# Attention and expert layers on one core: new engine orders, normalisation on ScalarE, halves of x from PSUM, expert rows by a transposing DMA

**Profiler page.** One profiled execution on the slowest core, in us unless ns is written; L12 is line 12 of the kernel. 1 busy time (PEld: TensorE's weight loads), 2 busy tenths in 40 slices (PEclk: granted clock), 3 DMA queues, 4 the chain that ended last, 5 costly groups with the idle time before them and its releaser, 6 DMA issues.

```text
span 697.6 us, 15603 instructions
## 1 busy us (share of the span) xinstructions
PE 568.8 (82%) x4647; PEld 467.7 (67%) x4648; DVE 460.9 (66%) x873; ACT 325.4 (47%) x589; POOL 445.5 (64%) x493
## 2 busy tenths in 40 slices
PE   1789878686868697773099999999999999999883
PEld 0368566665666676663078888888888888887662
DVE  6779999999999989845335555555555555545331
ACT  4355727373655646142065554444444444444431
POOL 3033848676767676758416677777777777776632
PEclk9988989797979888885589999999999999999998
DMA  8102323333332334333623333333343433333311
GB/s 246 62 1 61 122 91 114 130 110 125 113 113 92 114 99 115 100 86 118 201 76 46 58 60 60 57 59 61 61 61 61 61 61 50 64 48 47 47 17 23
DMA packets 43053, 57.33 MB, mean 82 GB/s; under 512 B 4226, under 2 KB 37506, under 8 KB 43010
## 3 DMA queue, kind: packets, MB, share of 16 engines
q1 hardware_dynamic: 29716, 38.96, 19.4%
q0 software_dynamic: 13296, 17.83, 15.4%
HBM read 32.10 MB, written 24.68 MB: 81 GB/s over the span
## 4 chain that ended last, share of the span: by engine, by line
PE 52%; DVE 29%; issue 8%; POOL 5%; DMA 2%; ACT 2%; SPq 0%; POOLq 0%; DVEq 0%; ACTq 0%
PE ps L559 28%; PE ps L573 14%; DVE ff L775 4%; DVE ff L751 3%; DVE chosen L824 3%; PE ps L546 2%; PE ps L569 2%; DVE xs L739 2%; POOL dispatched_rows L1043 2%; PE ps L382 2%; DVE sm L800 1%; DVE xn L864 1%; DVE st L727 1%; DVE xr L856 1%; DVE at L785 1%
## 5 line engine op out<-in xcount | busy, mean ns | idle before, releaser
L559 PE MATMUL ps<-xT,wes 128*128 128x256 f16 (+1 forms) x1872 | 203.3, 265 | 1.1 <-issue 0.9
L559 PEld LDWEIGHTS ps<-xT,wes 128*128 x1872 | 172.5, 98 | 24.9 <-issue 2.9
L1126 POOL DMA_INDIRECT out<-x2T,token x71 | 116.7, 1644 | 93.4 <-DVE x2T L1006 76.1
L1043 POOL DMA_INDIRECT dispatched_rows<-rows,dest x64 | 66.1, 1033 | 52.7 <-issue 30.3
L701 ACT ACTIVATE xT<-ps 128x1024 f16<-128x1024 f16 (+1 forms) x39 | 37.0, 948 | 121.1 <-PE ps L546 121.1
L993 DVE TENSOR_SCALAR ff<-ff 128x1024 f32<-128x1024 f32 (+1 forms) x20 | 12.9, 644 | 98.5 <-ACT ff L709 98.5
L993 DVE TENSOR_SCALAR at<-at 128x1024 f32<-128x1024 f32 (+1 forms) x19 | 12.9, 680 | 76.5 <-ACT at L709 76.5
L1054 POOL TENSOR_TENSOR wes<-wst,wes 128x1024 f16<-128x1024 f32 (+1 forms) x24 | 56.5, 2356 | 9.7 <-ACT wes L610 9.4
L573 PE MATMUL ps<-wes,ots 128*128 x432 | 53.4, 273 | 0.0
L707 ACT ACTIVATE kk<-ps,b1s 128x256 f32<-128x256 f32 (+1 forms) x80 | 36.3, 453 | 36.5 <-PE ps L559 34.5
L775 DVE RECIPROCAL ff<-ff 128x512 f32<-128x512 f32 x16 | 52.9, 3341 | 0.1
(11 more groups left out here) (155 smaller groups left out, 1200.7 us busy)
## 6 DMA issues: line engine op xcount, KB each, us to landing
wst<-we SPq DMA_DIRECT2D x24, 512.0 KB, 3.7
rows<-dispatched_rows SPq DMA_DIRECT2D x32, 260.0 KB, 2.7
xs<-x SPq DMA_DIRECT2D x8, 512.0 KB, 3.7
xr<-x SPq DMA_DIRECT2D x8, 512.0 KB, 3.6
out<-xr SPq DMA_DIRECT2D x8, 512.0 KB, 3.2
dispatched_rows<-pads SPq DMA_DIRECT2D x9, 260.0 KB, 3.2
out<-x2T,token POOLq DMA_INDIRECT x71, 3.9
dispatched_rows<-rows,dest POOLq DMA_INDIRECT x64, 3.0
```

Source lines behind the costliest of these rows:

```text
L559: mm = pe.matmul(bank(j)[:, g * RT:g * RT + i.rows], lhs, xTm(i)[:, 2 * c + k, :], start=n == 0, stop=n == len(terms) - 1)
L1043: pool.indirect_dma_start(rows_dram, bass.IndirectOffsetOnAxis(ap=dest[:, z.par, i, c_:c_ + 1], axis=0), rows_i[:, z.par, c_, :], None).th ...
L1126: pool.indirect_dma_start(out, bass.IndirectOffsetOnAxis(ap=token[:, z.slot, s:s + 1], axis=0), y_of(z)[:, s], None, compute_op=ALU.add).t ...
```

**Old kernel.**

| | before |
|---|---|
| median of 3 runs | 702.38 us |
| the profiled execution's own time | 699.41 us |
| its span in the profile | 697.6 us |
| mean granted TensorE clock | 0.913 of full speed |
| busy over the span: TensorE, VectorE, ScalarE, GpSimd | 568.8, 460.9, 325.4, 445.5 us |
| 351 to 495 us (tiles): TensorE, VectorE, ScalarE, GpSimd busy | 144.00, 73.46, 72.99, 94.81 of 144.00 us |
| plain load of 256 rows of a tile, issue to landing (median) | 2.7 us |
| indirect DMA that adds 128 rows to the output, issue to landing (median) | 3.9 us |
| 128x1024 subtraction on VectorE in the tiles (line 1000) | 1.22 to 1.23 us |

**Reference program.**

```python
# x: 8 sequences x 512 tokens x 256, fp32; 2 heads of 128; 8 experts, 512 wide, top 2
x = x + attention(layernorm(x))
    # q = silu(x Wq'); f = sigmoid(x Wk'); k = 1 - f; decay = sigmoid(f); v = x Wv'
    # per head: S = decay[:, None] * S + k[:, None] * v[None, :];  o = q S   (token by token)
    # out = rmsnorm(o) Wo'
x = x + experts(layernorm(x))
    # gate = x Wg; two largest, softmax of the two
    # h = swiglu(W1[e] x + b1[e]); y = W2[e] h + b2[e]; weighted sum of the two
```

**Change tried.** On VectorE, both normalisations go to ScalarE (with a shift that GpSimd computes), the copies ahead of the scan and behind it go away, and the casts of the chosen experts go away. The input x is transposed once, in fp32, instead of as two fp16 halves; the halves are cut behind the transposes, from PSUM, the high one by ScalarE and the low one by VectorE, where GpSimd did the low one before. The orders of TensorE, ScalarE, VectorE and GpSimd in an iteration are new; VectorE's and TensorE's state step of a sequence moves to the next iteration. In the tiles TensorE's transposes and ScalarE's copy of them are gone: a transposing DMA on SyncE's queue writes the rows already transposed, and a second small DMA brings the token numbers and weights, which GpSimd had copied out. The diff is cut to its core.

```diff
...
             def tile_in(j, c):
                 i = Tile(j, c)
-                wait_apart(sp, ("tx_done", i.upto(1, -3)),
-                               ("meta_ready", i.upto(2, -6)))
+                wait_apart(sp, ("g1_done", i.upto(FJ, -3 * FJ)),
+                               ("added", i.upto_parts(16, 4)))
                 row = sp.value_load(roff[0:1, bass.ds(i.n, 1)], min_val=0, max_val=SPARE)
-                sp.dma_start(row_buffer(rows_i, i), rows_dram[bass.ds(row, i.rows), :].rearrange("(s p) n -> p s n", p=P)).then_inc(xg_in[i.slot], 16)
+                sp.dma_start_transpose(xTm(i), rows16_dram[bass.ds(row, i.rows), 0:2 * D]).then_inc(xg_in[i.slot], 16)
+                sp.dma_start(meta(i, I32), rows_dram[bass.ds(row, i.rows), D:D + 4].rearrange("(s p) n -> p s n", p=P)).then_inc(xm_in[i.slot], 16)
...
-            def transposed_x(b, part):
+            def transposed_x(b):
                 wait(pe, "xT_ready", b.upto(2, 0))
                 wait(pe, "x2_ready", b.upto(C, -C))
-                wait(pe, ("xh_ready", "xl_ready")[part], b.upto(1))
+                wait(pe, "xn_ready", b.upto(C))
                 for k in range(KD):
                     for c in range(C):
-                        mm = pe.transpose(bank16(part)[:, k * L + c * P:k * L + (c + 1) * P],
-                                          xhl[:, part, c, k * P:(k + 1) * P], identh)
+                        mm = pe.transpose(bank(k)[:, chunk(c)], xs[:, b.par, c, k * P:(k + 1) * P], ident)
                 mm.then_inc(S["t1_done"], 1)
...
                 if p:
                     project_heads(a, 1, "kp_done")
+                if m:
+                    states(b)
                 if r:
                     transposed_x2(z, last=not p)
                 if p:
                     project_heads(a, 0, "qp_done")
-                if r and p:
+                if m:
+                    outputs(b)
+                if r:
                     gates(z, last=not m)
                 if m:
-                    outputs(b)
-                if r and not p:
-                    gates(z, last=not m)
-                if r and not last:
-                    ranks(z)
-                if m:
                     squares(b)
-                    mixed(b, last=not p)
-                if r and last:
-                    ranks(z)
                 if p:
                     project_v(a)
+                if m:
+                    mixed(b, last=not p)
+                if r:
+                    ranks(z)
+                if n:
+                    transposed_x(a1)
                 if p:
-                    scores(a)
-                    keys(a)
-                if n:
-                    transposed_x(a1, 0)
-                    transposed_x(a1, 1)
-                if p:
-                    states(a)
+                    for h in range(NH):
+                        keys(a, h)
+                        scores(a, h)
...
-            def tile_transposed(i):
-
-                wait(pe, xg_in[i.slot], i.turn * 16 + 16)
-                wait(pe, "xtc_ready", i.upto(1, -1))
-                for part in range(2):
-                    for k in range(KD):
-                        for s in range(i.parts):
-                            mm = pe.transpose(bank16(4 + i.par)[:, (2 * part + k) * i.rows + s * P:(2 * part + k) * i.rows + (s + 1) * P],
-                                              row_buffer(rows, i)[:, s, part * D + k * P:part * D + (k + 1) * P], identh)
-                mm.then_inc(S["tx_done"], 1)
-
             def up(i, e):
-                pe.wait_ge(S["xtc_ready"], i.upto(1))
+                pe.wait_ge(xg_in[i.slot], i.turn * 16 + 16)
...
+            def normalise1(a):
+                act.wait_ge(S["rstd1"], a.upto(2))
+                for c in range(C):
+                    act.activation(xs[:, a.par, c], xs[:, a.par, c], ACT.Identity, bias=sh1[:, c:c + 1], scale=rs1[:, c:c + 1])\
+                        .then_inc(S["xn_ready"], 1)
+
+            def normalise2(b):
+                act.wait_ge(S["rstd2"], b.upto(2))
+                wait(act, "x2t_done", b.upto(KD, 0))
+                wait(act, "rowlo_ready", b.upto(1, 0))
+                for c in range(C):
+                    act.activation(xn2[:, c], xr[:, c], ACT.Identity, bias=sh2[:, c:c + 1], scale=rs2[:, c:c + 1])\
+                        .then_inc(S["xn2_ready"], 1)
+
+            def high_half(a):
+                act.wait_ge(S["t1_done"], a.upto(1))
                 wait(act, "vp_done", a.upto(2, 0))
-                act.activation(xT[:, part], bank16(part).rearrange("p (k t) -> p k t", t=L), ACT.Copy)\
-                    .then_inc(S["xT_ready"], 1)
+                act.activation(xT[:, 0], ps[:, 0:KD, :], ACT.Copy).then_inc(S["xT_ready"], 1)
...
+                    act.wait_ge(S["sig_k"], a.upto(2 * NH, NH))
+                    act.activation(starts(resets), starts(ff), ACT.Sigmoid).then_inc(S["dec_ready"], 1)
+                    act.activation(rest(dd), rest(ff), ACT.Sigmoid).then_inc(S["dec_ready"], 1)
+                    wait(act, "a_done", a.upto(NH, 0))
+                    wait(act, "kt_done", a.upto(NH, 0))
+                    for h in range(NH):
                         act.activation(kk[:, h], bank(2 + h), ACT.Sigmoid, scale=-1 / (SX * SW)).then_inc(S["sig_k"], 1)
-                if p:
-                    act.wait_ge(S["sig_k"], a.upto(2 * NH))
-                    act.activation(ff[:], ff[:], ACT.Sigmoid).then_inc(S["dec_ready"], 1)
...
+                if n:
+                    normalise1(a1)
...
+            def scan(a):
+
+                dve.wait_ge(S["dec_ready"], a.upto(2))
+                dve.tensor_tensor_scan(ff[:], dd[:], resets[:], 0.0, ALU.mult, ALU.add).then_inc(S["scan_done"], 1)
...
+            def low_half(a):
+                dve.wait_ge(S["xT_ready"], a.upto(2, 1))
+                dve.tensor_tensor(xT[:, 1], ps[:, 0:KD, :], xT[:, 0], ALU.subtract).then_inc(S["xT_ready"], 1)
...
-                step(dve.tensor_copy(chosen[:].rearrange("p i c -> p c i"), lidx[:, :, 0:2]))
-                experts = const("eidx").unsqueeze(1).unsqueeze(1).broadcast_to((P, 2, C, E))
-                step(dve.tensor_tensor(onehot[:], experts, chosen[:].unsqueeze(3).broadcast_to((P, 2, C, E)), ALU.is_equal))
+                experts = const("eidx").unsqueeze(1).broadcast_to((P, C, E))
+                for i in range(2):
+                    step(dve.tensor_tensor(onehot[:, i], experts, lidx[:, :, i:i + 1].broadcast_to((P, C, E)), ALU.is_equal), hold=i == 1)
...
-                last = m and not p
+                if m:
+                    states(b)
                 if p:
-                    decays(a)
-                if r:
-                    route_a(z)
-                if p:
+                    scan(a)
                     queries(a)
-                if r and not last:
-                    route_b(z)
-                if p:
-                    dve.wait_ge(S["qt_ready"], a.upto(1))
+                    middles(a)
+                    scaled_queries(a)
                     inverse_decays(a, 0)
                 if m:
                     dve.wait_ge(S["ss_done"], b.upto(1))
                     dve.tensor_scalar(ssv[:], bank(4)[:, 0:C], 1 / D, EPS_RMS, ALU.mult, ALU.add).then_inc(S["ssv_ready"], 1)
                 if p:
                     inverse_decays(a, 1)
+                if r:
+                    route_a(z)
+                if m:
+                    residual(b)
+                    dve.wait_ge(S["x2_ready"], b.upto(C))
+                    wait(dve, "rstd2", b.upto(2, 0))
+                    row_stats(b, xr, st2, mv2, "ln2_stats", "ln2_mv")
+                if r:
+                    route_b(z)
                 if n:
-                    normalise1(a1)
-                if m:
-                    residual(b)
+                    low_half(a1)
                 if p:
                     masks(a)
-                if m:
-                    dve.wait_ge(S["x2_ready"], b.upto(C))
-                    row_stats(b, xr, st2, mv2, "ln2_stats", "ln2_mv")
                 if t:
                     stats1(a2)
-                if r and last:
-                    route_b(z)
-                if m:
-                    normalise2(b)
-                if p:
-                    states(a)
...
+                if m:
+                    low_parts(0)
+                    root_mean_square()
+                if r:
+                    low_rows()
+                if p:
+                    divided_keys(0)
+                    divided_keys(1)
+                if m:
+                    rstd(b, mv2, "ln2_var", rs2, sh2, "rstd2", "ln2_mv", "xn2_ready")
+                    low_parts(1)
+                if r:
                     wait_apart(pool, ("route_b", z.upto(ROUTE_B)), ("rowlo_ready", z.upto(1)), ("tok_ready", z.upto(1)))
                     dispatch(0)
+                if m:
+                    low_parts(2)
+                if r:
                     dispatch(1)
-
```

(198 more changed lines are left out.)

89 lines of the change are left out of this document (34 added, 55 removed).

**Predicted.** VectorE was taken to limit the attention iterations (35.53 of 36.95 us) and TensorE, never idle, the tiles. 702 - 20 (iterations) - 18 (tiles) = 664 us, range 638 to 692.

**Effect.** Faster: a run takes 6.1% less time than it did.

Four runs of the changed kernel took 659.24 to 661.73 us, median 660.9 us; the kernel before took 703.0 us in four. The ratio is 0.9394, with a 95% interval of 0.9356 to 0.9432: 42 us less. The forecast was 664 us, 38 less.

A forecast was written before the change was run, and what follows sets the result against it.

The forecast's parts named there:

- the drain: Stretch between the attention iterations and the expert tiles: forecast to stay about even.
- The tiles: Expert tiles, TensorE never idle: period from 8.94 to 8.44 us without transposes, about 18 us saved.
- the 0.50 us: Expert part: time by which TensorE's transposes push the next layer back, taken as saved in each of 32 full tiles.
- The opposing case: Expert part: transposing row load, also waiting for an earlier scatter, takes 9 us; kernel ends near 740 us; chance of slower 0.11.
- The iterations: Attention part: each of seven falls from 36.95 to about 34 us, 3 us saved each, some 20 us.
- waits in its order: Attention part: VectorE waits for squares and residual, the next key projection for x's low half; chain about 34 us.
- the cast of the chosen experts: Attention part: VectorE operation counted as 4.6 us of work removed, of 11.4 us together.
- The copy of the middles: Attention part: VectorE operation counted as 1.9 us of work removed, of 11.4 us together.

**Why the prediction was right, and where it was not.**

**The main cause.** The kernel got faster because its attention iterations, which VectorE's order sets, lost VectorE's two normalisations, and because its tiles lost TensorE's transposes. With both normalisations put back on VectorE and all else changed, the kernel took 679.69 us, 18.8 more than the 660.9 of the changed kernel. With the tile part of the change alone it took 683.87 us, 20.1 less than the 703.99 of the kernel before. What is left between those two kernels, 4.2 us, is what the new orders, the split from PSUM and the missing copies and casts are worth together, with both normalisations on VectorE. The traces put 24.6 us of the gain in seven iterations, 14.5 us in the tiles and 0.9 us in the drain between them; why the tile part alone was timed at 20.1 us less stays open.

**The tiles: the mechanism was right, a little too large.** The forecast was that TensorE is never idle there, that a tile of 8.94 us falls to 8.44 without its transposes, and that this is worth 18 us. The period measured 8.49 us, so 0.45 us a tile, 12.7 us from the third full tile to the last; the half tiles gave 2.1 us more, the start took a little back, and the stage as a whole gave 14.5 us in the trace. The mis-sized term is the 0.50 us, read from the starts of two weight loads.

**The opposing case did not come.** The fear was that the transposing load lands too late, as it now also waits for the scatter of four tiles before: it had about 5 us by that reading, and at 9 us the kernel was to end near 740 us. It landed in 3.2 us and had 3.5 us to spare. The Trainium skill (Advanced Engine Details and Errata, X-Bar Transpose) calls transposing loads as fast as regular ones; here it was 3.2 us for 256 rows of 1,024 bytes against 2.7 us for the plain load of 260 KB in the kernel before, so 0.5 us slower.

**The iterations: the length was right, the reason was not.** The forecast was 34 us, for the reason that VectorE's work falls to about 26 us (35.53 less 11.4 plus 1.2, which is 25.3) and that waits in its order, for the squares, the residual and the low half of x, fill it up. The iteration measured 33.7 us. But in the stretch that was read VectorE was shown busy for 32.23 of 33.82 us. The step that failed is the one that counted the cast of the chosen experts as 4.6 us of work that the change takes off. It was a wait of VectorE for GpSimd, and the change handed it to the next operation in line: the sum of the one-hots went from 0.18 to 5.41 us, and both end within 0.05 us of the end of an unbroken row of GpSimd operations. Two runs show it. With the casts alone taken out of the kernel before, the comparison behind them took 4.7 us instead of 0.22 and the kernel was 4 us faster; the four long casts hold 18 us. With that sum replaced in the changed kernel by a comparison that reads the logits in PSUM, it took 0.18 us, an iteration 29.86 us and the kernel 647.0 us, 13.9 less. The copy of the middles, booked as 1.9 us of work, looks like another wait (it ends 0.03 us after a GpSimd subtraction, and takes 0.17 us in three of eight sequences), but no run was made for it. So the change left on the table what the forecast had booked as gained. Without the wait in the sum, 5.2 us, VectorE's busy time was 27.0 us, near the forecast; what filled the iteration up was that wait and 1.6 us of idle time, not some 8 us of waits in order. Two errors nearly cancelled, the work that stayed as a wait and the in-order waits that were guessed in its place, and that the length came out is in part luck.

The Trainium skill (SBUF — State Buffer, Who interferes with whom) says that a VectorE instruction with two inputs in SBUF contends with a GpSimd instruction that reads SBUF, and that one with at most one such input, outside the modes that use both ports, does not. By that, the sum (two inputs in SBUF) waits and the comparison with PSUM does not, and the runs agree: 5.41 and 0.18 us. The cast, and the first normalisation once it was back on VectorE, have one tensor input and were held up too (4.60 us, and 4.74 us for the first of four operations); whether they ran in such a mode no run here shows.

**The sum.** The forecast took 3 us from each of seven iterations, some 20 us, and held the drain even. The drain was, to 0.9 us. The seven iterations gave 1.5 to 5.2 us each, 24.6 us together, and the 4.6 us that the forecast had too few there made up for the tiles' 3.5 us too many.

**What to carry to other kernels.**

A tiny VectorE operation that the profile shows busy for microseconds may be a wait, as the cast and the sum were here. Look in the timeline at what GpSimd does until it ends, and don't book its time as saved when you remove the operation: here the wait passed to a comparison and a sum with two inputs in SBUF, and to a normalisation with one, while a comparison that reads an input from PSUM went through. Work that ScalarE did beside it was a real gain on a VectorE that was full, and a load that transposes on its way was worth TensorE's transposes once it landed ahead of its use.

**What the runs showed of the hardware that was not expected.**

- The wait does not end with the GpSimd operation that runs when VectorE's instruction comes. It lasted over five in a row (1.04, 2.12, 0.18 and two that took 2.47 together) and ended with the last. Not every such operation waits: the subtraction just ahead of the sum, 128x4 and with both inputs in SBUF, took 0.17 us while the first of the five was shown running. What in a GpSimd operation holds VectorE up is not shown.
- It seems to go the other way too. Beside VectorE's scan, whose two inputs are in SBUF, GpSimd's scatter took 2.73 us instead of 0.99 in the changed kernel, and 2.72 or 2.73 at the same place in four more iterations. This is read from the timeline; no run isolates it:

```profile
172.63 0.99 POOL L1018 DMA_INDIRECT dispatched_rows<-rows,dest  x1 [0.17 <-issue]
...
173.60 2.28 DVE L735 TENSOR_TENSOR_SCAN ff<-dd,resets 128x1024 f32<-128x1024 f32 x1
...
173.92 2.73 POOL L1018 DMA_INDIRECT dispatched_rows<-rows,dest  x1 [0.31 <-issue]
```

- The four operations of the first normalisation took 0.92 us in the mean on VectorE in the kernel before and 1.49 with the new orders, the second's 0.41 and 0.93. With the new orders the first of the four has 4.74 us and the others 0.32 each, and it ends 0.16 us after GpSimd's row: the time shown for the same instruction depends on what GpSimd does beside it.
- TensorE's clock fell in the iteration, and not only behind the wait. In the changed kernel the granted clock was 0.52 between 182.6 and 187.6 us, near the lower of its two levels (1.2 of 2.4 GHz). The wait of that iteration begins only at 187.71, and in the 9.00 us before 182.6 TensorE was shown busy throughout, last with the experts' scores and the sums of squares. With the mask from PSUM, so without the wait, a low stretch remains at the same place (busy time by stretch, the changed kernel and then that one; the clock stands third from the end):

```profile
182.60:187.60 5.00, 5.00 (x26) 3.57 (x25) 4.82 (x17) 2.95 (x6) 4.38 (x5) 0.52 0.15 53
```

```profile
174.00:178.40 4.40, 4.40 (x28) 3.37 (x28) 4.40 (x3) 3.88 (x6) 3.38 (x7) 0.61 0.14 52
```

Over the whole iteration the clock was 0.85 with the wait and 0.89 without. That VectorE's wait costs TensorE clock fits this, but what makes the clock fall is not shown.
